# Two local-attention stages whose five engine queues are each laid out anew, as one sequence over three half-layers

## The chip, the cores and the metric

The kernel runs on the 8 cores of one Trainium2 chip. Every core runs the same program on its own sequence (512 tokens of 128 features) with all weights; no data passes between cores. The metric is the device time of the slowest core in microseconds (us). Engines: PE does matrix products, DVE and ACT do elementwise work and read PE's results out of PSUM, POOL does elementwise work in SBUF alone, SP issues the DMAs. Each works off its own queue in order and waits on semaphores.

## The reference, cut to what matters

Eight blocks follow one another, each between two layer norms. The change touches blocks two and four, stacks of local-attention layers: `L0_ffn` with 6 layers, 16 heads and windows of 32 tokens, and `L1_ffn` with 2 layers, 8 heads and windows of 64. One layer:

```python
h = shift_token(x)                       # half of the features come from the token before
q, k, v = split(h @ Wqkv, 3)             # per head, 64 wide
q = l2norm(q) * qs;  k = l2norm(k) * ksc # norm over a head's 64 features
q = q * cos * scale + rotate_half(q) * sin * scale
k = k * cos / scale + rotate_half(k) * sin / scale
sim = where(mask, -max, einsum(q, k) * 8.0)  # own window and the one before, causal
x = x + (softmax(sim) @ v) @ Wo
h = layernorm(shift_token(x)) * lg + lb
a, g = split(h @ W1 + b1, 2)
x = x + (a * gelu(g)) @ W2 + b2
```

## The kernel before, in words

Both stages are built by `local_layers`. A layer's 512 tokens are done in two halves of 256; a *half-layer* is numbered `i` (12 in the first stage, 4 in the second), `i // NC` is its layer. Its steps, with the engine and the name of the helper function that issues them:

- PE `turn_input` transposes the half's input; ACT `keep_input` and DVE `rest_of_input` write it to SBUF as a rounded part and its rest (`hT`).
- PE `project(i, u)`, u = 0 to 3: q (even u) and k (odd u) of a tile of 128 tokens, three passes of 512 columns per 512 outputs, into PSUM banks 0/1 or 2/3. ACT `square`, DVE `norms`, ACT `root` (square root) and DVE `over_length` (reciprocal) give the inverse lengths; DVE `rotate` gives the two rotary products; POOL `rotated` adds them and `unit` multiplies by the inverse length. PE `turn_unit` transposes the result, ACT `keep_turned` keeps it (`qT`, `kT`).
- PE `scores(i, n)`: a block of 8 heads, into the same banks 0/1 (even n) or 2/3 (odd n). DVE `maximum`, ACT `exponent` (8 instructions), DVE `sums`, POOL `weigh` (before the change an unnamed loop) make probabilities; PE `turn_probs` transposes them, ACT `keep_probs` keeps them (`pT`).
- PE `project_values(i, m)`: v, piece by piece through the one bank 7; DVE `keep_values` copies each out (`va`). PE `weigh_values(i, n)` makes the attention output, ACT `keep_out` keeps it (`aoT`).
- PE `mix_heads`, DVE `add_attention`, PE `shift_tokens`, DVE `moments`, ACT `deviation`, DVE `normalise`, PE `turn_normed`, ACT `keep_normed` (`hnT`), PE `gate_and_up(i, c)`, ACT `gelu`, DVE `hidden`, PE `down`, DVE `add_mlp` (`y`): the second half of the layer, in banks 6 and 7.
- Once per layer ACT `upper_part` and POOL `split` cut the next layer's projection weights into a rounded part and its rest, and POOL `tables` scales the rotary tables.

The first stage has 8 pieces of v, 4 blocks of scores and 16-head tiles (`HG == 2`); the second has 4 pieces, 2 blocks and 8-head tiles (`HG == 1`).

Nothing is scheduled by a tool at run time: each engine's queue is the order in which its function (`pool`, `act`, `dve`, `pe`) calls these helpers. Before, each has a loop over `i` in which the second half of half-layer `i - 1` is written between the steps of the first half of `i`, and the projections of `i + 1` follow at the end. A helper waits for its inputs and, where it writes to a PSUM bank or a buffer that is used over again, for the reader before it; which one that is follows from the fixed order and stands in the helper. ACT holds the tables of one set of functions at a time; exponential, square root and GELU each need another load (`ACT_TABLE_LOAD` in the trace). Before, only the GELU table is called for ahead of its use, by a one-column activation (`early`).

Of the kernel before, what the change touches and what calls it, by code (L numbers as in the profile page):

```python
# [669 lines left out]
def local_layers(nc, C, plan, start, name, H, DEPTH, WIN):  # L670
# [18 lines left out]
    step_of = [min(m // 2, NU - 2) + 1 for m in range(PIECES)]  # L689
# [32 lines left out]
    early = S.sb("early", [P, 1])  # L722
# [26 lines left out]
    def pool(eng):  # L749
# [20 lines left out]
        def split(l, x):  # L770
# [10 lines left out]
        def rotated(i, u):  # L781
# [3 lines left out]
        def unit(i, u):  # L785

# [6 lines left out]
        for i in range(CHUNKS):  # L793
            for u in range(U):
                rotated(i, u)
                unit(i, u)
            for n in range(NU):
                eng.wait_ge(*V.at(i, "rec", n))
                nc.gpsimd.tensor_tensor(pr[:, n % 4], pr[:, n % 4],  # L799
                                        rec[:, n % 4, :].unsqueeze(2).to_broadcast([P, 8, NK]),  # L800
                                        ALU.mult).then_inc(*G(i, "probs", n))
                if (i + 1) % NC == 0 and i + 1 < CHUNKS:
                    if n == NU - 2:
                        split((i + 1) // NC, 0)
                        tables((i + 1) // NC)
                    if n == NU - 1:
                        split((i + 1) // NC, 1)
                        split((i + 1) // NC, 2)

    def act(eng):  # L810
        def keep_input(i):

# [6 lines left out]
        def square(i, u):  # L819
            eng.wait_ge(*PE.at(i, "qk", u))  # L820
            if u >= 2:
                eng.wait_ge(*V.at(i, "n2sum", u - 2))
# [4 lines left out]
        def root(i, u):  # L827

# [3 lines left out]
        def keep_turned(i, u):  # L832
# [23 lines left out]
        def keep_out(i, n):  # L856
# [5 lines left out]
        def deviation(i):  # L862
# [3 lines left out]
        def keep_normed(i):  # L866
# [6 lines left out]
        def gelu(i, c):  # L873
# [1617 lines left out]
```

## Time and profile before

| | us |
|---|---|
| median of 3 runs | 1387.45 (1378.77 to 1402.62) |
| the profiled execution | 1390.11 |
| its span on the slowest core, first to last instruction | 1388.3 |
| first stage, first `turn_input` to last `y`: 139.66 to 815.08 | 675.42 |
| second stage, likewise: 911.93 to 1101.47 | 189.54 |

The page of the profile tells the slowest core, core 7; the spans of the eight cores lie between 1370.3 and 1388.3 us. The two stages are 62% of the span. Times inside are counted from the span's start.

### The profile page before, as it was taken

How to read it: one execution, taken by the hardware profiler on the slowest of the kernel's cores; microseconds unless marked ns; L12 is line 12 of the kernel's file. 1: busy time of each engine (PE TensorE's matmuls, PEld its weight loads, DVE VectorE, ACT ScalarE, POOL GpSimd, SP SyncE). 2: the span in 40 equal slices, each digit the busy share in tenths (PEclk: the TensorE clock that was granted, in tenths of full speed). 3: DMA queues.
4: the chain of work that ended last, by engine and by line, in shares of the span. 5: the costliest groups of instructions: out<-in, count | busy, mean ns of one | idle time of the engine just before them, and what ended most of it. 6: DMA issues, size and time to landing. Idle time of an engine off the chain costs nothing. (4 is left out here: it accounts for less than half of the span.)

```text
span 1388.3 us, 21680 instructions; the slowest of 8 cores (1370.3 to 1388.3 us)
## 1 busy us (share of the span) xinstructions
PE 1043.6 (75%) x8521; PEld 785.0 (57%) x8521; DVE 825.0 (59%) x1707; ACT 627.7 (45%) x1396; POOL 560.4 (40%) x414
## 2 busy tenths in 40 slices
PE   5995577878888878787878769957666786776852
PEld 4774455656666657566556555635444564564632
DVE  3663666666656566665575455345454248768967
ACT  3542446645555555654664627533544252122221
POOL 1441535635724635545555205443422124439100
PEclk9998789988777799898998989966899798888975
DMA  6001100110110100100000030010000210000000
GB/s 198 1 1 35 48 1 1 49 31 1 49 32 1 48 32 2 48 32 1 1 1 1 2 130 1 9 52 1 1 1 1 66 68 0 17 1 0 1 0 8
DMA packets 4613, 33.91 MB, mean 24 GB/s; under 512 B 416, under 2 KB 1440, under 8 KB 2080
## 3 DMA queue, kind: packets, MB, share of 16 engines
q1 hardware_dynamic: 4512, 32.51, 7.0%
q8 instruction: 69, 1.13, 0.3%
q14 instruction: 32, 0.26, 0.1%
HBM read 32.25 MB, written 0.26 MB: 23 GB/s over the span
## 5 line engine op out<-in xcount | busy, mean ns | idle before, releaser
L1127 PE MATMUL ps<-l0ffn_wqkv_upper,l0ffn_hT 128*96 128x512 f32 (+1 forms) x384 | 148.6, 472 | 87.1 <-DVE l0ffn_va L1027 42.1
L799 POOL TENSOR_TENSOR l0ffn_pr<-l0ffn_pr,l0ffn_rec 128x768 f32<-128x768 f32 x48 | 70.5, 1469 | 232.4 <-DVE l0ffn_rec L1022 232.4
L1127 PEld LDWEIGHTS ps<-l0ffn_wqkv_upper,l0ffn_hT 128*96 128x96 f32 (+1 forms) x384 | 65.6, 202 | 127.0 <-issue 76.0
L783 POOL TENSOR_TENSOR l0ffn_rq<-l0ffn_rq,l0ffn_r 128x1024 f32<-128x1024 f32 x48 | 114.4, 2384 | 50.6 <-DVE l0ffn_r L1002 50.6
L790 POOL TENSOR_TENSOR l0ffn_rq<-l0ffn_rq,l0ffn_rn 128x1024 f32<-128x1024 f32 x48 | 91.3, 1902 | 40.7 <-DVE l0ffn_rn L1011 37.8
L846 ACT ACTIVATE l0ffn_pr<-ps,l0ffn_negmax 128x96 f32<-128x96 f32 x384 | 94.6, 374 | 19.1 <-DVE l0ffn_negmax L1015 18.9
L853 ACT ACTIVATE l0ffn_pT<-ps 96x1024 f32<-96x1024 f32 x48 | 49.0, 1022 | 89.4 <-PE ps L1193 89.4
L824 ACT ACTIVATE l0ffn_squares<-ps 128x512 f32<-128x512 f32 x96 | 52.0, 594 | 82.3 <-PE ps L1127 82.3
L1027 DVE COPY l0ffn_va<-ps 96x512 f32<-96x512 f32 x96 | 65.7, 684 | 37.5 <-PE ps L1127 36.6
L983 DVE TENSOR_REDUCE l0ffn_n_or_least<-l0ffn_squares 128x16 f32<-128x1024 f32 x48 | 57.1, 1190 | 49.9 <-ACT l0ffn_squares L824 49.9
L1127 PE MATMUL ps<-l0ffn_wqkv_lower,l0ffn_hT 128*128 128x512 f32 (+1 forms) x192 | 86.5, 451 | 0.0
L1211 PE MATMUL ps<-l0ffn_pT,l0ffn_va 96*64 96x64 f32 x1536 | 64.4, 246 | 22.0 <-ACT l0ffn_norm L830 19.5
L1211 PEld LDWEIGHTS ps<-l0ffn_pT,l0ffn_va 96*64 96x64 f32 x1536 | 57.5, 158 | 39.6 <-ACT l0ffn_norm L830 24.1
L284 PE MATMUL ps<-ones,ident 128*128 128x128 f32 x288 | 44.8, 330 | 24.2 <-DVE bn_st L231 24.2
L1193 PE MATMUL ps<-ident,l0ffn_pr 128*96 128x128 f32 x384 | 61.3, 312 | 0.1
L1002 DVE TENSOR_TENSOR l0ffn_r<-ps,l0ffn_tables_scaled 128x512 f32<-128x512 f32 x96 | 61.3, 680 | 0.0
L1162 PE MATMUL ps<-ident,l0ffn_rq 128*128 128x128 f32 x384 | 57.5, 299 | 3.2 <-POOL l0ffn_rq L790 2.0
L996 DVE TENSOR_TENSOR l0ffn_rq<-ps,l0ffn_tables_scaled 128x1024 f32<-128x1024 f32 x48 | 57.8, 1203 | 0.4
L284 PEld LDWEIGHTS ps<-ones,ident 128*128 128x128 f32 x288 | 43.5, 243 | 25.3 <-issue 25.3
L1015 DVE TENSOR_REDUCE l0ffn_negmax<-ps 128x8 f32<-128x768 f32 x48 | 45.9, 955 | 17.5 <-PE ps L1183 17.5
L454 POOL TENSOR_TENSOR l0attn_pr<-l0attn_pr,l0attn_rec 128x512 f32<-128x512 f32 x32 | 33.3, 1040 | 54.3 <-DVE l0attn_rec L537 54.3
L1193 PEld LDWEIGHTS ps<-ident,l0ffn_pr 128*96 128x96 f32 x384 | 50.2, 145 | 8.3 <-issue 1.7
(461 smaller groups left out, 2628.5 us busy)
## 6 DMA issues: line engine op xcount, KB each, us to landing
weights<-in_l0ffn_qkv SPq DMA_DIRECT2D x6, 1600.0 KB, 7.9
weights<-in_l0ffn_rest SPq DMA_DIRECT2D x6, 1049.0 KB, 6.2
weights<-in_l2ffn SPq DMA_DIRECT2D x1, 2288.0 KB, 11.1
weights<-in_l3attn SPq DMA_DIRECT2D x1, 2209.0 KB, 16.7
weights<-in_l2attn SPq DMA_DIRECT2D x1, 1990.0 KB, 7.7
weights<-in_l0attn SPq DMA_DIRECT2D x1, 1712.0 KB, 10.5
weights<-in_l1ffn_qkv SPq DMA_DIRECT2D x2, 832.0 KB, 11.4
weights<-in_l1ffn_rest SPq DMA_DIRECT2D x2, 793.0 KB, 12.2
```

Of the source, the lines that this page charges most:

```text
L284: nc.tensor.matmul(C.ps[:, 0, 0:P], C.ident[:, :], C.ones[:, :], start=True, stop=True)
L783: nc.gpsimd.tensor_tensor(rq[:, u], rq[:, u], r2[:, u % 2], ALU.add).then_inc(*G(i, "rot", u))
L790: nc.gpsimd.tensor_tensor(v, v, rn[:, u % 2, :].unsqueeze(2).to_broadcast([P, H, E]), ALU.mult).then_inc(*G(i, "unit", u))
L799: nc.gpsimd.tensor_tensor(pr[:, n % 4], pr[:, n % 4], rec[:, n % 4, :].unsqueeze(2).to_broadcast([P, 8, NK]), ALU.mult).then_inc(*G(i, "pr ...
L846: nc.scalar.activation(pr[:, n % 4, h, :], score(n)[:, h // 4, h % 4, :], ACT.Exp, bias=nm[:, n % 4, h:h + 1]).then_inc(*A(i, "exp", n, h))
L996: nc.vector.tensor_tensor(dst, banks, cs.unsqueeze(1).to_broadcast([P, H, E]), ALU.mult).then_inc(*V(i, "cos", u))
L1002: last = nc.vector.tensor_tensor(dst[:, :, a:a + E // 2], banks[:, :, b:b + E // 2], sn[:, a:a + E // 2].unsqueeze(1).to_broadcast([P, H, ...
L1027: nc.vector.tensor_copy(va[0:NK, j, hf * 512:(hf + 1) * 512], C.bank(7, NK)).then_inc(*V(i, "va", m))
L1127: product = nc.tensor.matmul(out, hT[:, part, at:at + n], w[:, col:col + 512], start=(k == 0), stop=(k == 2))
L1162: product = nc.tensor.transpose(ps[:, 4 + c // 4, c % 4 * P:(c % 4 + 1) * P], rq[:, u, c * P:(c + 1) * P], C.ident[:, :])
L1193: product = nc.tensor.transpose(ps[0:NK, 4 + h // 4, h % 4 * P:(h % 4 + 1) * P], pr[:, n % 4, h, :], C.ident[:, :])
L1211: product = nc.tensor.matmul(ps[r:r + 64, 6, o:o + BQ], va[0:NK, 2 * t + b, v:v + E], pT[0:NK, n % 2, h % 2 * 4 + h // 2, b * BQ:(b + 1) * ...
```

## The change

The four loops are replaced by straight sequences, one for each kind of stage, repeated per half-layer. In the first stage's sequence one turn holds the end of half-layer `i`, the middle of `i + 1` and the beginning of `i + 2`; in the second stage it holds two half-layers at a time on PE. The order within a turn is new on every engine: score blocks go 1, 0, 3, 2 and v pieces 3, 2, 1, 0, 7, 6, 5, 4 in the first stage, and `rotate` can stand ahead of `norms`. The waits for a reused bank or buffer are no longer in the helpers but are given at the call (`past(...)`), where the order doesn't already imply them. ACT calls for each table ahead of its use (`fetch`): 5 loads per half-layer in the first stage where there were 3, and 3 in the second as before. Operations and their shapes are the same otherwise; SP's queue is the same.

```diff
...
+    def past(results, i, *name):
+
+        return results.at(i, *name) if there(i) else None
+
+    def hold(eng, after):
+
+        for point in after:
+            if point:
+                eng.wait_ge(*point)
...
+        def fetch(i, k, function):
+
+            nc.scalar.activation(early[:, k:k + 1], C.ones[:, 0:1], function).then_inc(*A(i, "early", k))
...
+        if HG == 2:
+            for i in range(-1, CHUNKS + 0):
+                if there(i):
+                    root(i, 2)
+                    fetch(i, 0, ACT.Exp)
+                    keep_probs(i, 1)
+                if turns(i):
+                    upper_part((i + 1) // NC, 0)
+                if there(i):
+                    keep_turned(i, 3)
+                    keep_out(i, 1)
+                    keep_turned(i, 2)
+                if there(i + 1):
+                    keep_input(i + 1)
+                if there(i):
+                    exponent(i, 3)
                     keep_probs(i, 0)
...
+                    exponent(i, 2)
+                    fetch(i, 1, ACT.Sqrt)
+                if there(i + 1):
+                    square(i + 1, 1)
+                if there(i):
+                    keep_out(i, 0)
+                    keep_probs(i, 3)
+                if there(i + 1):
+                    square(i + 1, 0)
+                if there(i):
+                    keep_out(i, 3)
+                    keep_probs(i, 2)
+                if there(i + 1):
+                    root(i + 1, 1)
+                if there(i):
+                    keep_out(i, 2)
+                if there(i + 1):
+                    square(i + 1, 3)
+                    root(i + 1, 0)
+                if turns(i + 1):
+                    upper_part((i + 2) // NC, 1)
+                if turns(i):
+                    upper_part((i + 1) // NC, 2)
+                if there(i + 1):
+                    keep_turned(i + 1, 1)
+                    root(i + 1, 3)
+                if there(i):
+                    deviation(i)
+                    fetch(i, 2, ACT.Gelu)
+                if there(i + 1):
+                    square(i + 1, 2)
+                if there(i):
+                    keep_normed(i)
+                    gelu(i, 2)
+                if there(i + 1):
+                    keep_turned(i + 1, 0)
+                if there(i):
+                    gelu(i, 1)
+                    gelu(i, 0)
+                    fetch(i, 3, ACT.Exp)
+                if there(i + 1):
+                    exponent(i + 1, 1)
+                    exponent(i + 1, 0)
+                    fetch(i + 1, 4, ACT.Sqrt)
...
+                    root(i + 1, 3)
+                    fetch(i + 1, 0, ACT.Gelu)
+                if turns(i):
+                    upper_part((i + 1) // NC, 2)
+                if there(i + 1):
+                    keep_turned(i + 1, 2)
+                if there(i):
+                    keep_normed(i)
+                    gelu(i, 0)
+                    gelu(i, 1)
+                if there(i + 1):
+                    keep_turned(i + 1, 3)
+                if there(i):
+                    gelu(i, 2)
+                    fetch(i, 1, ACT.Exp)
+                if there(i + 1):
+                    exponent(i + 1, 0)
+                if there(i + 2):
+                    keep_input(i + 2)
+                if there(i + 1):
+                    exponent(i + 1, 1)
+                    fetch(i + 1, 2, ACT.Sqrt)
+                if there(i + 2):
+                    square(i + 2, 0)
+                if there(i + 1):
...
-        def project(i, u):
+        def project(i, u, *after):
+            hold(eng, after)
             t, x = u // 2, u % 2
             at = WIN + tile(i, t) * P
             have_split(i // NC, x)
             eng.wait_ge(*V.at(i, "hT", 1))
-            if u >= 2:
-                eng.wait_ge(*V.at(i, "sin", u - 2))
-            elif i >= 1:
-                eng.wait_ge(*A.at(i - 1, "exp", NU - 2 + u, 7))
...
+        if HG == 2:
+            for i in range(-2, CHUNKS + 0):
+                if there(i):
+                    project_values(i, 6, past(V, i, "va", 7))
+                    scores(i, 2)
                     turn_probs(i, 0)
...
+                    project_values(i, 5, past(V, i, "va", 6))
+                if there(i + 1):
+                    project(i + 1, 1, past(A, i, "exp", 3, 7))
+                if there(i):
+                    weigh_values(i, 0)
+                    project_values(i, 4, past(V, i, "va", 5))
+                    turn_probs(i, 3)
+                if there(i + 1):
+                    project(i + 1, 0, past(A, i, "exp", 2, 7))
+                if there(i):
+                    weigh_values(i, 3)
+                    turn_probs(i, 2)
+                    mix_heads(i, 0, past(V, i, "va", 4))
+                    weigh_values(i, 2)
+                if there(i + 1):
+                    project(i + 1, 3, past(V, i + 1, "sin", 1))
+                if there(i):
+                    mix_heads(i, 1)
+                if there(i + 1):
+                    turn_unit(i + 1, 1)
+                if there(i):
+                    shift_tokens(i)
+                if there(i + 1):
+                    project(i + 1, 2, past(V, i + 1, "sin", 0))
+                if there(i):
+                    turn_normed(i)
+                if there(i + 1):
+                    turn_unit(i + 1, 0, past(A, i + 1, "qkT", 1))
+                if there(i):
+                    gate_and_up(i, 2)
+                    gate_and_up(i, 1)
+                    gate_and_up(i, 0, past(V, i, "hid", 2))
+                if there(i + 1):
+                    scores(i + 1, 1, past(V, i + 1, "sin", 3))
+                    scores(i + 1, 0, past(V, i + 1, "sin", 2))
+                    project_values(i + 1, 3, past(V, i, "hid", 0))
+                if there(i):
+                    down(i)
+                if there(i + 1):
+                    project_values(i + 1, 2, past(V, i + 1, "va", 3))
+                    turn_probs(i + 1, 1)
+                    project_values(i + 1, 1, past(V, i + 1, "va", 2))
+                    turn_unit(i + 1, 3, past(A, i + 1, "pT", 1))
+                    weigh_values(i + 1, 1, past(V, i, "y"))
+                    project_values(i + 1, 0, past(V, i + 1, "va", 1))
+                    turn_unit(i + 1, 2, past(A, i + 1, "qkT", 3))
+                if there(i + 2):
+                    turn_input(i + 2, past(A, i + 1, "aoT", 1))
+                if there(i + 1):
+                    project_values(i + 1, 7, past(V, i + 1, "va", 0))
+                    scores(i + 1, 3)
...
```

First place: PE in the first stage, half-layer 2, where the v pieces stand (`l0ffn_wqkv_...` with 96 rows are v pieces, two rows each; `l0ffn_pr` is `turn_probs`, `y` is `turn_input`). Before:

```order
L1193 MATMUL ps<-ident,l0ffn_pr 96x128 x8
L1127 MATMUL ps<-l0ffn_wqkv_upper,l0ffn_hT 96x512 x2
L1127 MATMUL ps<-l0ffn_wqkv_lower,l0ffn_hT 96x512
L1127 MATMUL ps<-l0ffn_wqkv_upper,l0ffn_hT 96x512 x2
L1127 MATMUL ps<-l0ffn_wqkv_lower,l0ffn_hT 96x512
L1127 MATMUL ps<-l0ffn_wqkv_upper,l0ffn_hT 96x512 x2
L1127 MATMUL ps<-l0ffn_wqkv_lower,l0ffn_hT 96x512
L1193 MATMUL ps<-ident,l0ffn_pr 96x128 x8
L1121 MATMUL ps<-ident,y 128x128 x2
```

After (`l0ffn_hid` is `down` of the half-layer before, `l0ffn_rq` is `turn_unit`, `l0ffn_va` is `weigh_values`):

```order
L1297 MATMUL ps<-l0ffn_wqkv_upper,l0ffn_hT 96x512 x2
L1297 MATMUL ps<-l0ffn_wqkv_lower,l0ffn_hT 96x512
L1421 MATMUL ps<-weights,l0ffn_hid 128x128 x6
L1297 MATMUL ps<-l0ffn_wqkv_upper,l0ffn_hT 96x512 x2
L1297 MATMUL ps<-l0ffn_wqkv_lower,l0ffn_hT 96x512
L1356 MATMUL ps<-ident,l0ffn_pr 96x128 x8
L1297 MATMUL ps<-l0ffn_wqkv_upper,l0ffn_hT 96x512 x2
L1297 MATMUL ps<-l0ffn_wqkv_lower,l0ffn_hT 96x512
L1324 MATMUL ps<-ident,l0ffn_rq 128x128 x8
L1369 MATMUL ps<-l0ffn_pT,l0ffn_va 64x64 x16
```

Pieces that stood back to back now have another step of PE between each two.

Second place: ACT in the first stage, around GELU and the first exponentials (`bn_rs` is `deviation`, `l0ffn_hnT` `keep_normed`, `l0ffn_ge` `gelu`, `l0ffn_pr` `exponent`, `l0ffn_qT` and `l0ffn_kT` `keep_turned`). Before:

```order
L864 ACTIVATE bn_rs<-bn_mv,eps 128x2
L910 ACT_TABLE_LOAD
L910 ACTIVATE l0ffn_early<-ones 128x1
L870 ACTIVATE l0ffn_hnT<-ps,weights 128x256
L876 ACTIVATE l0ffn_ge<-ps,weights 128x256 x2
L838 ACTIVATE l0ffn_qT<-ps 128x8x128
L876 ACTIVATE l0ffn_ge<-ps,weights 85x256
L846 ACT_TABLE_LOAD
L846 ACTIVATE l0ffn_pr<-ps,l0ffn_negmax 128x96 x8
L838 ACTIVATE l0ffn_kT<-ps 128x8x128
```

After:

```order
L917 ACTIVATE bn_rs<-bn_mv,eps 128x2
L943 ACT_TABLE_LOAD
L943 ACTIVATE l0ffn_early<-ones 128x1
L877 ACTIVATE l0ffn_squares<-ps 128x512 x2
L924 ACTIVATE l0ffn_hnT<-ps,weights 128x256
L931 ACTIVATE l0ffn_ge<-ps,weights 85x256
L892 ACTIVATE l0ffn_qT<-ps 128x8x128
L931 ACTIVATE l0ffn_ge<-ps,weights 128x256 x2
L943 ACT_TABLE_LOAD
L943 ACTIVATE l0ffn_early<-ones 128x1
L898 ACTIVATE l0ffn_pr<-ps,l0ffn_negmax 128x96 x16
L943 ACT_TABLE_LOAD
```

Two blocks of exponentials now stand together, with a table load on either side; no `kT` copy stands between them.

Third place: ACT in the second stage, the same stretch (`l1ffn_hT` is `keep_input` of the half-layer after). Before:

```order
L876 ACTIVATE l1ffn_ge<-ps,weights 128x256 x2
L838 ACTIVATE l1ffn_qT<-ps 128x4x128
L876 ACTIVATE l1ffn_ge<-ps,weights 85x256
L846 ACT_TABLE_LOAD
L846 ACTIVATE l1ffn_pr<-ps,l1ffn_negmax 128x128 x8
L838 ACTIVATE l1ffn_kT<-ps 128x4x128
L846 ACTIVATE l1ffn_pr<-ps,l1ffn_negmax 128x128 x8
```

After:

```order
L931 ACTIVATE l1ffn_ge<-ps,weights 128x256 x2
L892 ACTIVATE l1ffn_kT<-ps 128x4x128
L931 ACTIVATE l1ffn_ge<-ps,weights 85x256
L943 ACT_TABLE_LOAD
L943 ACTIVATE l1ffn_early<-ones 128x1
L898 ACTIVATE l1ffn_pr<-ps,l1ffn_negmax 128x128 x8
L870 ACTIVATE l1ffn_hT<-ps 64x256 x2
L898 ACTIVATE l1ffn_pr<-ps,l1ffn_negmax 128x128 x8
```

The second `kT` copy moved from behind the first exponentials to ahead of the table load.

## Rows read from the trace of the kernel before

**Rows 1.** The page's first line.

```profile
span 1388.3 us, 21680 instructions; the slowest of 8 cores (1370.3 to 1388.3 us)
```

**Rows 2.** Busy time by stretch, first stage, core 7: start to first y, and on.

```profile
core 7: us, PE busy (x) PEld busy (x) DVE busy (x) ACT busy (x) POOL busy (x), PEclk, DMA share, GB/s
139.66:226.14 86.48, 62.99 (x571) 47.62 (x571) 54.96 (x89) 41.93 (x94) 40.78 (x20) 0.83 0.06 20
226.14:276.64 50.50, 39.16 (x443) 29.93 (x442) 33.53 (x58) 32.50 (x71) 32.85 (x21) 1.00 0.12 34
226.14:772.07 545.93, 442.77 (x4421) 339.69 (x4420) 335.92 (x580) 310.74 (x686) 278.82 (x165) 0.87 0.07 21
```

**Rows 3.** PE in time order, half-layer 1 to 2 (start, duration, line, count [idle before <-releaser]).

```profile
228.00 0.50 PE L1177 MATMUL ps<-l0ffn_mask,ident_bf 128*128 128x384 bf16 x2
...
229.25 0.70 PE L1127 MATMUL ps<-l0ffn_wqkv_upper,l0ffn_hT 128*96 128x512 f32 x2
...
231.08 0.68 PE L1127 MATMUL ps<-l0ffn_wqkv_upper,l0ffn_hT 128*96 128x512 f32 x2 [0.90 <-DVE l0ffn_va L1027]
...
243.00 0.70 PE L1127 MATMUL ps<-l0ffn_wqkv_upper,l0ffn_hT 128*128 128x512 f32 x2 [2.52 <-POOL l0ffn_tables_scaled L767]
...
248.06 0.73 PE L1127 MATMUL ps<-l0ffn_wqkv_upper,l0ffn_hT 128*128 128x512 f32 x2 [0.26 <-POOL l0ffn_wqkv_lower L774]
...
249.65 1.15 PE L1211 MATMUL ps<-l0ffn_pT,l0ffn_va 96*64 96x64 f32 x32
...
258.58 1.03 PE L1162 MATMUL ps<-ident,l0ffn_rq 128*128 128x128 f32 x8
259.45 3.74 PE L1221 MATMUL ps<-weights,l0ffn_aoT 128*128 128x128 f32 x32
...
265.17 0.49 PE L1230 MATMUL ps<-l0ffn_yb,ident 128*128 128x128 f32 x2 [1.11 <-DVE l0ffn_yb L1031]
...
269.36 1.99 PE L1247 MATMUL ps<-l0ffn_hnT,weights 128*128 128x256 f32 x8
```

**Rows 4.** ACT in time order, the same half-layer.

```profile
230.38 1.97 ACT L846 ACTIVATE l0ffn_pr<-ps,l0ffn_negmax 128x96 f32<-128x96 f32 x8 [0.70 <-DVE l0ffn_negmax L1015]
...
251.85 1.02 ACT L853 ACTIVATE l0ffn_pT<-ps 96x1024 f32<-96x1024 f32 x1 [1.01 <-PE ps L1193]
252.89 1.28 ACT L830 ACT_TABLE_LOAD   x1
254.19 0.22 ACT L830 ACTIVATE l0ffn_norm<-l0ffn_n 128x16 f32<-128x16 f32 x1
254.31 0.58 ACT L859 ACTIVATE l0ffn_aoT<-ps 128x512 f32<-128x512 f32 x1
...
258.77 1.09 ACT L824 ACTIVATE l0ffn_squares<-ps 128x512 f32<-128x512 f32 x2 [1.96 <-PE ps L1127]
...
266.89 0.30 ACT L864 ACTIVATE bn_rs<-bn_mv,eps 128x2 f32<-128x2 f32 x1 [1.77 <-DVE bn_mv L1040]
...
268.50 0.20 ACT L910 ACTIVATE l0ffn_early<-ones 128x1 f32<-128x1 f32 x1
268.74 0.57 ACT L870 ACTIVATE l0ffn_hnT<-ps,weights 128x256 f32<-128x256 f32 x1
```

**Rows 5.** DVE in time order, the same half-layer.

```profile
233.22 0.96 DVE L1015 TENSOR_REDUCE l0ffn_negmax<-ps 128x8 f32<-128x768 f32 x1 [0.51 <-PE ps L1183]
...
271.04 0.48 DVE L1053 SCALAR_TENSOR_TENSOR l0ffn_hid<-ps,weights,l0ffn_ge 128x256 f32<-128x256 f32 x1 [2.02 <-ACT l0ffn_ge L876]
```

**Rows 6.** The page's costliest groups: DVE's copies of v, | busy, mean ns | idle before.

```profile
L1027 DVE COPY l0ffn_va<-ps 96x512 f32<-96x512 f32 x96 | 65.7, 684 | 37.5 <-PE ps L1127 36.6
```

**Rows 7.** Busy time by stretch, the second stage's third half-layer.

```profile
1027.18:1068.00 40.82, 26.87 (x240) 20.42 (x238) 21.19 (x48) 19.66 (x45) 13.00 (x10) 0.92 0.00 1
```

**Rows 8.** PE in time order, second stage: ahead of a block of scores.

```profile
978.63 1.01 PE L1177 MATMUL ps<-l1ffn_mask,ident_bf 128*128 128x512 bf16 x2 [4.17 <-ACT l1ffn_kT L838]
```

**Rows 9.** A stretch of the first stage at another granted clock.

```profile
318.60:350.60 32.00, 24.40 (x227) 17.18 (x228) 17.94 (x35) 20.95 (x50) 14.11 (x13) 0.81 0.00 1
```

More of the change, by code:

```diff
@@ L731, in loaded, with there, turns @@
         return C.loaded[f"{name}_{pack}"], 16
+    def there(i):
+        return 0 <= i < CHUNKS
+    def turns(i):
+        return there(i) and i % NC == NC - 1 and i + 1 < CHUNKS
+    def past(results, i, *name):
[4 more added lines that the diff above has]
+                eng.wait_ge(*point)
     def score(n):
@@ L768, in tables, with split @@
                                             sc[:, :, b:b + E // 2], ALU.mult).then_inc(*G(l, "table", x, a))
-        def split(l, x):
+        def split(l, x, *after):
+            hold(eng, after)
             at = slice(x * INNER, (x + 1) * INNER)
@@ L791, in unit, with weigh @@
                                     ALU.mult).then_inc(*G(i, "unit", u))
[L793 to L808, printed above, removed]
+        def weigh(i, n, *after):
+            hold(eng, after)
+            eng.wait_ge(*V.at(i, "rec", n))
+            nc.gpsimd.tensor_tensor(pr[:, n % 4], pr[:, n % 4],
+                                    rec[:, n % 4, :].unsqueeze(2).to_broadcast([P, 8, NK]),
+                                    ALU.mult).then_inc(*G(i, "probs", n))
@@ L810, in act, with keep_input @@
     def act(eng):
-        def keep_input(i):
+        def keep_input(i, *after):
+            hold(eng, after)
             at = WIN + i % NC * TC
@@ L1048, in normalise, with hidden @@
                                         ALU.subtract, ALU.mult).then_inc(*V(i, "normed", t))
-        def hidden(i, c):
+        def hidden(i, c, *after):
+            hold(eng, after)
             m, cols = hid_rows[c], layers[i // NC]["cols"]
@@ L1116, in pe, with turn_input @@
     def pe(eng):
-        def turn_input(i):
+        def turn_input(i, *after):
+            hold(eng, after)
             if i >= NC:
@@ L1187, in scores, with turn_probs @@
             product.then_inc(*PE(i, "S", n))
-        def turn_probs(i, n):
+        def turn_probs(i, n, *after):
+            hold(eng, after)
             eng.wait_ge(*G.at(i, "probs", n))
-            eng.wait_ge(*(A.at(i, "pT", n - 1) if n >= 1 else A.at(i, "qkT", U - 1)))
             for h in range(8):
@@ L1214, in weigh_values, with mix_heads @@
             product.then_inc(*PE(i, "O", n))
-        def mix_heads(i, t):
+        def mix_heads(i, t, *after):
+            hold(eng, after)
             wo = layers[i // NC]["wo"]
             eng.wait_ge(*loaded(f"rest_{i // NC}"))
-            eng.wait_ge(*A.at(i, "aoT", NU - 1))
+            for n in range(t * HG, (t + 1) * HG):
+                eng.wait_ge(*A.at(i, "aoT", n))
             for c in range(CH):
@@ L1249, in gate_and_up, with down @@
             product.then_inc(*PE(i, "gate_up", c))
-        def down(i):
+        def down(i, *after):
+            hold(eng, after)
             w2 = layers[i // NC]["w2"]
-            eng.wait_ge(*V.at(i, "hid", HC - 1))
+            for c in range(HC):
+                eng.wait_ge(*V.at(i, "hid", c))
             for t in range(CT):
```

561 lines of the change are left out of this document (311 added, 250 removed).

## The prediction

> **What bounds the kernel now.** The page's first line gives a span of 1388.3 us for the slowest core [rows 1]; the execution itself took 1390.1, so 1.8 lies outside, and the median of the runs, 1387.45, is 0.2% lower. My sum is made against 1390.1. I read busy time by stretch first, because the two stages the change touches repeat one pattern. In the first stage one half-layer takes (772.07 - 226.14) / 10 = 54.6 us [rows 2]. PE is busy 44.3 of them, DVE 33.6, ACT 31.1, POOL 27.9 (the same row over 10). So no engine is full, though PE is nearest. One half-layer ran wholly at PE's upper clock (granted 1.00): 50.5 us, PE busy 39.2, idle 11.3 [rows 2]. Then PE in time order, to see what the idle time waits for. It is made of many waits, each one a step written behind something of another engine that was not ready: 0.90 us behind DVE's copy of a v piece wherever two pieces stand in a row, 2.52 between a half-layer's input and its first projection, 1.11 ahead of the token shift [rows 3]. The second stage is worse: 40.8 us a half-layer with PE busy 26.9 at a granted clock of 0.92 [rows 7]. Its longest wait, 4.17 us ahead of a block of scores, is for a copy of kT [rows 8], which ACT has written behind a table load and eight exponentials (third place of the order). These are waits of order, not of work. That is what this change rewrites, so the question is which waits the new order has.
>
> **The change part by part.** *First stage, one turn of the new order.* PE's work stays 39.2 us at full clock. DVE stays at 33.5. ACT gets two more table loads and four more one-column activations: 2 x 1.28 + 4 x 0.20 = 3.4 on top of 32.5 [rows 2, 4], so 35.9. POOL keeps 32.9 in half-layers that prepare the next layer. All are under PE's 39.2, so the period is at least that, and it is longer only by the waits that the order leaves on PE. I followed the calls of one turn through the four queues, each at the duration of its row, and noted who is last at each step. With p the older half-layer and c the younger, the chain that closes on itself is:
>
> A. PE: v piece 6, scores 2, turn_probs 0 of p: 0.9 + 1.25 + 0.9 = 3.05. (Scores from one start to the next, 228.00 to 229.25; a v piece ends 0.90 before 231.08; eight transposes take 258.58 to 259.45.) [rows 3]
> B. ACT: keep_probs 0, exponent 2, the square root's table, square 1 of c, keep_out 0, keep_probs 3: 1.02 + 1.97 + 1.48 + 1.09 + 0.58 + 1.02 = 7.16 [rows 4].
> C. PE: weigh_values 3, turn_probs 2, mix_heads 0, weigh_values 2, project 3 of c, mix_heads 1, turn_unit 1 of c: 1.1 + 0.9 + 1.8 + 1.1 + 1.6 + 1.8 + 0.9 = 9.2 (a projection is 248.06 to 249.65, both mix_heads 259.45 to about 263.0) [rows 3].
> D. PE and DVE: token shift and moments, start of the one to start of the deviation: 266.89 - 265.17 = 1.72 [rows 3, 4].
> E. ACT: deviation, GELU's table, square 2 of c, keep_normed: 0.30 + 1.48 + 1.09 + 0.57 = 3.44 [rows 4].
> F. gate_and_up 2, its GELU and its hidden: start to start 271.04 - 269.36 = 1.68, and 0.48 = 2.16 [rows 3, 5].
> G. PE gate_and_up 0, scores 1 of c, DVE maximum 1: 1.0 + 1.25 + 0.96 = 3.2 [rows 3, 5].
> H. ACT: exponent 1, exponent 0, the square root's table, a root, the exponential's table, keep_probs 1: 2 x 1.97 + 2 x 1.48 + 0.22 + 1.02 = 8.1 [rows 4].
> I. PE: turn_unit 3, weigh_values 1, v piece 0, turn_unit 2, turn_input (a third of eight transposes, 0.3), v piece 7, scores 3: 0.9 + 1.1 + 0.9 + 0.9 + 0.3 + 0.9 + 1.25 = 6.25; then A again.
>
> The sum is 44.3. A hand-over costs (0.90 - 0.684) / 2 = 0.11 [rows 3, 6]; some eight that no row above contains make 0.8: **45.1 us at full clock**, 5.4 less than the 50.5. PE's idle time becomes 45.1 - 39.2 = 5.9 in pieces of at most about 1.3, where the longest was 2.52. What happens to the single waits: the v pieces' 0.90 goes where another step of PE stands between (first place of the order); the input is transposed a good half turn ahead of its projection; in their place ACT's table loads, 4 x 1.48 = 5.9 of the chain, are now late. The two added loads cost their 3.0 in B and H, since PE's next step is queued behind them; they are already in the sum.
>
> Other queues that the steps pass: POOL's splits and tables for the next layer (10 us more in every second turn [rows 2]) stand behind unit 2 and between two weigh calls and end, in my walk, 1 to 5 us before PE or DVE want them; cover gone, that costs up to those 10 us in every second half-layer, 5 a turn. ACT's three rounded copies stand where ACT waits for PE; nothing, or 1.1 us each if that cover is gone. The loads of SP start when the last split is done, more than half a turn before use; nothing. The waits given at the call are the same dependences as before: nothing, both ways.
>
> *The loop over layers.* Half-layer i + 2 needs y of i. From the first turn_input to the first y it takes 86.5 us now [rows 2]; two turns have to hold that, so the period can't be under 43.2. 45.1 is above it.
>
> *The clock.* The stage's mean is 0.87 now [rows 2]; the one half-layer at 1.00 had the same waits, so these alone don't hold it down. With the waits shorter I take 0.95, nearer to 1.00 than to 0.87. PE's share of the chain is 3.05 + 9.2 + 0.8 + 1.0 + 2.25 + 6.25 = 22.6, so 0.95 adds 22.6 x 0.053 = 1.2: 46.3 a turn (45.1 at 1.00, 48.5 at 0.87). Ten turns: 10 x (54.6 - 46.3) = **83 saved** (61 to 95).
>
> *Filling and draining.* The first 86.5 us have one half-layer alone for 40 of them; turn by turn I get about 78: 8 saved (0 to 12). The last interval, 815.08 - 772.07 = 43.0, becomes about 35: 8 saved (0 to 10).
>
> *Second stage.* The same walk leaves PE idle 4 of the 14.0 us per half-layer [rows 7]: the 4.17 for kT goes, four v pieces in a row become pieces with steps between, the input comes early. 26.9 + 4 = 31 against 40.8, three times: 30. The first and last stretches, by the same waits met once: 12. **42 saved** (20, if half of them come back under other names, to 60, if all idle time but 4 goes in filling too).
>
> Sum: 83 + 8 + 8 + 42 = 141; 1390.1 - 141 = **1249**. With every bound: 1390.1 - 177 = 1213 to 1390.1 - 81 = 1309.
>
> *A rule weighed.* The row of ACT shows a table load of 1.28 that starts 0.02 after the step before it ends, and the next activation 1.30 after the load's start [rows 4]. The Trainium skill ("ScalarE: Activation LUTs", "What ACT_TABLE_LOAD costs") adds a drain of about 1.38 to each switch, 2.66 in all. By that the chain's four loads would make a turn 5.5 longer and the gain 55 smaller; the trace doesn't agree, there is no such gap in this row.
>
> **The rivals.**
> *The clock gives it back.* In one stretch of 32 us core 7 had a granted clock of 0.81 with PE as busy as elsewhere [rows 9]. A denser PE on all cores may hold that all along. Then a turn is 45.1 + 22.6 x 0.235 = 50.4 and ten save 42; with 16 for the ends and 36 for the second stage, 1390 - 94 = 1296. For it: it already happens at a lower density. Against: most of the stage ran at 1.00 between its falls. The Trainium skill ("TensorE: Matmul & The Clock Gate", "Seeing it yourself") has such a rule: from three cores of a die with dense matmuls on, the die's PE clock falls to 13/16 while the load lasts. The 0.81 of the row agrees.
> *Some queue couples more tightly than my walk.* One step placed a little too early in an in-order queue stops all behind it, in every turn. Taken at the best half-layer of now, 50.5 to 54.6 a turn, the first stage gives 0 to 41, the second 20 to 42, the ends 0 to 16: 1291 to 1370, middle 1335. For it: three half-layers share each queue, and PE has 37 steps a turn with some 20 waits. Against: every wait I found has its price in the chain.
> *Slower: PE's clock at its lower level.* If waits that are spread evenly kept PE at 1.2 GHz, a turn would be 45.1 + 22.6 = 67.7, ten would lose 131, and with nothing from the second stage the time is 1521. It decides where 45.1 + 22.6 (1/c - 1) passes 54.6: a mean granted clock c of 0.70. Against: the stage has 0.87 with longer waits.
> *The overlap does not come about*, the loop over layers taking over 2 x 54.6 = 109 us: against the 86.5 it would need 23 us of new waits; I give it nothing of its own beside the second rival.
>
> **How the numbers follow.** Forecast (1213 to 1280, 1249 likeliest) 0.67; clock at 0.81 0.20, a third of it above 1309; tight queues 0.10, two thirds above 1309; slower 0.03. 1213 to 1312 leaves out some 0.05 below and 0.15 above. A difference of 2%, 28 us, is about what can be told from none. Faster by more (under 1362): 0.67 + 0.20 + 0.06 = 0.93. Within it 0.04, slower 0.03.
>
> **What would show it.** After: first-stage intervals between y's of 45 to 48 us; PE busy over 85% in them; no 0.9 us waits for v copies in a row; ACT's waits short, its table loads ahead of PE's remaining waits; second stage about 147 us; granted clock of the stage at 0.95 or more. The forecast is wrong if the interval stays above 50 with the clock at 1.00 (a queue), or if the clock is near 0.81 (the first rival).

## The result and the profile after

The changed kernel takes 1227.63 us (median), the kernel before 1385.38 in the same comparison: a ratio of 0.888, interval 0.884 to 0.891. Ratios here and below are to the kernel before, with a 95% interval, and count fast runs alone; a median can also hold a run of a slower state, in which the cores of one die show a lower clock and a longer time. The prediction said 1249, 1213 to 1312. The profiled execution took 1228.94, its slowest core (6) 1227.1. Its page's first line and its busy time by stretch, cut as before at the ends of y, answer to [rows 1, 2, 7]. The stretches are, in the first stage, start to first y, ten half-layers and the last y, and in the second stage the third half-layer; the columns are those of [rows 2]:

```profile
span 1227.1 us, 21673 instructions; the slowest of 8 cores (1208.8 to 1227.1 us)
```

```profile
138.85:217.78 78.93, 60.62 (x568) 44.88 (x569) 56.58 (x94) 48.59 (x110) 39.82 (x20) 0.85 0.06 22
217.78:656.62 438.84, 387.99 (x4422) 301.06 (x4421) 326.69 (x581) 337.05 (x745) 278.14 (x166) 1.00 0.08 26
656.62:692.65 36.03, 26.36 (x318) 20.20 (x316) 12.80 (x26) 20.64 (x40) 6.70 (x5) 1.00 0.01 2
...
872.80:899.50 26.70, 22.97 (x238) 17.91 (x238) 20.94 (x50) 19.41 (x46) 13.01 (x10) 1.00 0.01 2
```

The ten half-layers take 43.9 us each, at a granted clock of 1.00 throughout, where they took 54.6 at 0.87. PE is busy 38.8 of them. The sum over the stretches of the two slowest cores: first stage 675.4 to 553.8, saving 121.6; second stage 189.5 to 135.6, saving 53.9; what lies around them 523.3 to 537.7, losing 14.3.

PE in time order over one turn of the new order, the places that answer to [rows 3] (start, duration, line, count, idle before). L1324 is turn_unit, L1369 weigh_values, L1390 the token shift, L1401 turn_normed, L1409 gate_and_up, L1297 a projection or a v piece:

```profile
307.63 1.09 PE L1324 MATMUL ps<-ident,l0ffn_rq 128*128 128x128 f32 x8 [1.24 <-ACT l0ffn_pT L904]
...
313.92 0.70 PE L1297 MATMUL ps<-l0ffn_wqkv_upper,l0ffn_hT 128*96 128x512 f32 x2
...
323.82 1.15 PE L1369 MATMUL ps<-l0ffn_pT,l0ffn_va 96*64 96x64 f32 x32 [0.53 <-ACT l0ffn_pT L904]
...
332.95 0.39 PE L1390 MATMUL ps<-l0ffn_yb,ident 128*128 128x128 f32 x2
...
336.09 0.44 PE L1401 MATMUL ps<-ident,nb 128*128 128x128 f32 x2 [0.91 <-DVE nb L1157]
...
338.07 1.96 PE L1409 MATMUL ps<-l0ffn_hnT,weights 128*85 128x256 f32 x8 [0.67 <-ACT l0ffn_hnT L924]
340.24 1.13 PE L1409 MATMUL ps<-l0ffn_hnT,weights 128*128 128x256 f32 x4 [0.21 <-DVE l0ffn_hid L1164]
341.20 0.49 PE L1340 MATMUL ps<-l0ffn_mask,ident_bf 128*128 128x384 bf16 x2
...
344.38 0.71 PE L1297 MATMUL ps<-l0ffn_wqkv_upper,l0ffn_hT 128*96 128x512 f32 x2 [0.49 <-DVE l0ffn_hid L1164]
...
347.37 0.70 PE L1297 MATMUL ps<-l0ffn_wqkv_upper,l0ffn_hT 128*96 128x512 f32 x2 [0.71 <-DVE l0ffn_va L1133]
```

Nearly all of PE's idle time in the turn, 4.98 of 5.09, is in these waits and one of 0.22; the longest is 1.24. ACT at the same turn, steps B, E and H of the chain, with the table loads that answer to [rows 4] (L943 is the fetch, L898 exponent, L904 keep_probs, L917 the deviation):

```profile
315.05 1.96 ACT L898 ACTIVATE l0ffn_pr<-ps,l0ffn_negmax 128x96 f32<-128x96 f32 x8 [1.77 <-DVE l0ffn_negmax L1119]
317.05 1.02 ACT L904 ACTIVATE l0ffn_pT<-ps 96x1024 f32<-96x1024 f32 x1
317.97 1.92 ACT L898 ACTIVATE l0ffn_pr<-ps,l0ffn_negmax 128x96 f32<-128x96 f32 x8
319.91 1.28 ACT L943 ACT_TABLE_LOAD   x1
321.21 0.20 ACT L943 ACTIVATE l0ffn_early<-ones 128x1 f32<-128x1 f32 x1
...
334.77 0.30 ACT L917 ACTIVATE bn_rs<-bn_mv,eps 128x2 f32<-128x2 f32 x1 [0.40 <-DVE bn_mv L1149]
335.09 1.28 ACT L943 ACT_TABLE_LOAD   x1
...
343.57 3.82 ACT L898 ACTIVATE l0ffn_pr<-ps,l0ffn_negmax 128x96 f32<-128x96 f32 x16 [0.18 <-DVE l0ffn_negmax L1119]
347.41 1.28 ACT L943 ACT_TABLE_LOAD   x1
...
349.03 1.28 ACT L943 ACT_TABLE_LOAD   x1
```

Each step of the chain can be read from one start to the next; the turn that follows begins 43.86 later. So the measured column adds up to the period by itself; what it tests is each step against its sum of rows:

| step | from, to (start of) | predicted | measured |
|---|---|---|---|
| A | 313.92 v piece 6, 317.05 keep_probs 0 | 3.05 | 3.13 |
| B | to 323.82 weigh_values 3 | 7.16 | 6.77 |
| C | to 332.95 token shift | 9.2 | 9.13 |
| D | to 334.77 deviation | 1.72 | 1.82 |
| E | to 338.07 gate_and_up 2 | 3.44 | 3.30 |
| F | to 340.24 gate_and_up 0 | 2.16 | 2.17 |
| G | to 343.57 exponent 1 | 3.2 | 3.33 |
| H | to 307.63 + 43.86 turn_unit 3 | 8.1 | 7.92 |
| I | 307.63 to 313.92 | 6.25 | 6.29 |
| sum | | 44.3 + 0.8 | 43.86 |

Step A has a twin that the walk didn't name: exponent 3, which had waited for DVE's maximum, ends at 315.05 + 1.96 = 317.01, just ahead of keep_probs 0. So a shorter A alone should give next to nothing, which wasn't tried.

### The profile page after: what moved, and what is told of

Same layout as the page of the kernel before. It is cut to its first block and busy times, and to the rows that moved or that the text cites. A ratio compares the mean times of both kernels' runs of the same rounds, so it can differ in the third digit from the quotient of the medians.

```text
span 1227.1 us, 21673 instructions; the slowest of 8 cores (1208.8 to 1227.1 us)
## 1 busy us (share of the span) xinstructions
PE 979.7 (80%) x8504; PEld 740.2 (60%) x8521; DVE 819.1 (67%) x1707; ACT 664.6 (54%) x1479; POOL 557.2 (45%) x414
## 5 line engine op out<-in xcount | busy, mean ns | idle before, releaser
L1297 PE MATMUL ps<-l0ffn_wqkv_upper,l0ffn_hT 128*96 128x512 f32 (+1 forms) x384 | 134.2, 431 | 21.0 <-DVE l0ffn_va L1133 8.7
L898 ACT ACTIVATE l0ffn_pr<-ps,l0ffn_negmax 128x96 f32<-128x96 f32 x384 | 92.6, 369 | 26.1 <-DVE l0ffn_negmax L1119 26.0
L1133 DVE COPY l0ffn_va<-ps 96x512 f32<-96x512 f32 x96 | 64.0, 667 | 54.3 <-PE ps L1297 54.0
L943 ACT ACT_TABLE_LOAD x72 | 92.4, 1283 | 1.3
L1297 PEld LDWEIGHTS ps<-l0ffn_wqkv_upper,l0ffn_hT 128*96 128x96 f32 (+1 forms) x384 | 59.1, 180 | 38.4 <-DVE l0ffn_va L1133 11.6
L1297 PE MATMUL ps<-l0ffn_wqkv_lower,l0ffn_hT 128*128 128x512 f32 (+1 forms) x192 | 77.0, 401 | 0.0
L1324 PE MATMUL ps<-ident,l0ffn_rq 128*128 128x128 f32 x384 | 51.3, 277 | 19.2 <-ACT l0ffn_pT L904 13.7
L1369 PE MATMUL ps<-l0ffn_pT,l0ffn_va 96*64 96x64 f32 x1536 | 55.3, 225 | 8.0 <-ACT l0ffn_pT L904 8.0
L1369 PEld LDWEIGHTS ps<-l0ffn_pT,l0ffn_va 96*64 96x64 f32 x1536 | 48.7, 138 | 20.8 <-ACT l0ffn_pT L904 13.4
L1324 PEld LDWEIGHTS ps<-ident,l0ffn_rq 128*128 128x128 f32 x384 | 43.7, 142 | 27.7 <-ACT l0ffn_pT L904 19.3
L227 ACT ACTIVATE bn_ve<-bn_mv,eps 128x4 f32<-128x4 f32 x16 | 4.8, 297 | 93.8 <-DVE bn_mv L235 93.8
```

Source lines behind the costliest of these rows:

```text
L898: nc.scalar.activation(pr[:, n % 4, h, :], score(n)[:, h // 4, h % 4, :], ACT.Exp, bias=nm[:, n % 4, h:h + 1]).then_inc(*A(i, "exp", n, h))
L943: nc.scalar.activation(early[:, k:k + 1], C.ones[:, 0:1], function).then_inc(*A(i, "early", k))
L1133: nc.vector.tensor_copy(va[0:NK, j, hf * 512:(hf + 1) * 512], C.bank(7, NK)).then_inc(*V(i, "va", m))
L1297: product = nc.tensor.matmul(out, hT[:, part, at:at + n], w[:, col:col + 512], start=(k == 0), stop=(k == 2))
L1324: product = nc.tensor.transpose(ps[:, 4 + c // 4, c % 4 * P:(c % 4 + 1) * P], rq[:, u, c * P:(c + 1) * P], C.ident[:, :])
L1369: product = nc.tensor.matmul(ps[r:r + 64, 6, o:o + BQ], va[0:NK, 2 * t + b, v:v + E], pT[0:NK, n % 2, h % 2 * 4 + h // 2, b * BQ:(b + 1) * ...
```

## The experiments

**The two stages apart.** In each kernel one stage keeps the function of the kernel before:

```diff
-    return local_layers(nc, C, plan, start, "l1ffn", HEADS1, DEPTH1, WIN1)
+    return local_layers_before(nc, C, plan, start, "l1ffn", HEADS1, DEPTH1, WIN1)
```

and the same on "l0ffn" in the other kernel.

> The new order in the first stage only; the second stage keeps the order of before. Theory 1 (the parts add up on an undisturbed core, and one core or another loses some 15 us to its clock in either kernel): on core 0, whose clock was not lowered, the first stage shrinks by 102 us (657 to 555), so the time is 1385 - 102 = 1283. Theory 2 (the first stage of the slowest core, 675 to 554, is what counts, and the 14 us that the last stages lose is a price of the denser second stage): 1385 - 121 = 1264. Both: y to y 43.9 us in the first stage at a granted clock of 1.00, the second stage as before, 190 us.

> The new order in the second stage only. Theory 1 (parts add up on an undisturbed core): core 0's second stage goes from about 192 to 134, so 1385 - 58 = 1327. Theory 2 (the last stages pay for the denser second stage with their clock): 1385 - 54 + 14 = 1345. Both: y to y 26.7 us there at a clock of 1.00, the first stage at 53 to 54.6 us a half-layer as before.

The first stage alone gives 1281.92, ratio 0.925 (0.919 to 0.930); the second alone 1325.86, ratio 0.957 (0.951 to 0.964). Theory 1 said 1283 and 1327, theory 2 1264 and 1345. Both lie within 2 us of theory 1, and theory 2's numbers lie outside the intervals. The parts add up: by the ratios 7.5 + 4.3 = 11.8% against 11.2% for both at once, within the intervals. Core 0 of the kernel before took 657 for the first stage where core 7 took 675.4; so of the 121.6 that the slowest core shows there, some 18 go with the 0.81 of [rows 9], which only cores 6 and 7 had in that stage. And the second stage doesn't make the last stages longer by its own density.

**A copy on the chain and off it.** Two copies that nothing reads, on ACT, in two places:

```diff
                     fetch(i, 0, ACT.Exp)
+                    copy_spare(i, 2)
                     keep_probs(i, 1)
```

```diff
                     root(i + 1, 1)
+                    copy_spare(i + 1, 2)
                 if there(i):
                     keep_out(i, 2)
```

> The changed kernel with two copies more on ACT in each turn of the first stage (128x768 each, near 0.8 us by the 1.05 us of a 128x1024 copy, 1.7 with the hand-over between them), just ahead of keep_probs 1, which is step H of the chain. Nothing reads them. Theory (the walked chain A to I is the period): each turn grows by the whole 1.7 us, 43.85 to 45.5, and the time by 11 to 12 times that, near 20 us. Rival (the period is set by PE's work and the hand-overs of its queue, ACT has 10 us free in a turn): nothing, under 3 us in all.

> The same two copies, but between root 1 and keep_out 2, where ACT waited 1.75 us for PE and 0.99 again a step later. Theory (walked chain): nothing, the turn stays at 43.9 and the time within 2 us. Rival (any ACT time counts, since the queues are coupled tightly): as on the chain, 1.7 us a turn and near 20 us.

Off the chain, busy time by stretch shows a turn of 43.84 with ACT 1.5 us busier than in the changed kernel (35.82 against 34.28 in the same turn; the changed kernel's line stands first):

```profile
305.83:349.69 43.86, 38.77 (x444) 30.11 (x443) 32.67 (x60) 34.28 (x76) 32.83 (x22) 1.00 0.12 36
306.05:349.89 43.84, 38.82 (x444) 30.09 (x443) 32.66 (x59) 35.82 (x78) 32.80 (x22) 1.00 0.10 36
```

The rival, that any ACT time counts, is out: 1222.77, ratio 0.884 (0.879 to 0.889). That is 5 us less than the changed kernel, where a difference within 2 was expected: two of the four runs took 1227 to 1228 as the changed kernel did, the other two 1218, with no core behind the rest at the end. On the chain the time is 1252.51, ratio 0.906 (0.902 to 0.911), 25 more than the changed kernel. Two turns of it by stretch, and PE's wait ahead of turn_unit 3 in each:

```profile
267.56:313.35 45.79, 39.03 (x444) 30.13 (x443) 32.66 (x59) 34.87 (x77) 22.78 (x13) 1.00 0.09 26
313.35:360.29 46.94, 40.26 (x444) 31.22 (x443) 32.67 (x60) 35.82 (x78) 32.79 (x22) 0.96 0.12 34
```

```profile
270.95 1.09 PE L1334 MATMUL ps<-ident,l0ffn_rq 128*128 128x128 f32 x8 [2.83 <-ACT l0ffn_pT L905]
...
316.75 1.26 PE L1334 MATMUL ps<-ident,l0ffn_rq 128*128 128x128 f32 x8 [2.84 <-ACT l0ffn_pT L905]
```

PE's wait grew by 1.59, nearly all of the 1.70 that the copies took, and three of the ten turns are 45.4 to 45.8: the walked chain. The other seven are 46.9 to 48.1, which no theory said. There the granted clock falls about the end of that wait, to PE's lower level (0.50, 1.2 GHz), here from 317 to 321:

```profile
315.00:317.00 2.00, 0.25 (x2) 0.25 (x3) 0.00 (x0) 2.00 (x3) 2.00 (x2) 1.00 0.00 0
317.00:319.00 2.00, 2.00 (x28) 1.68 (x28) 0.00 (x0) 1.60 (x2) 2.00 (x2) 0.64 0.00 0
319.00:321.00 2.00, 2.00 (x21) 1.58 (x18) 0.00 (x0) 0.67 (x2) 2.00 (x2) 0.51 0.00 0
321.00:323.00 2.00, 2.00 (x15) 1.44 (x13) 0.69 (x1) 0.81 (x1) 2.00 (x4) 1.00 0.00 0
```

One such fall costs 46.95 - 45.45 = 1.5 us. It is what the order of before had in most half-layers: 50.5 at 1.00, and more at 0.87. On core 0 of that kernel, which had no stretch at 0.81, the clock fell sixteen times in the ten half-layers. Nine of these falls begin within 2 us of the end of a wait of 1.83 us ahead of weigh_values, four by one of 2.3 to 2.5, and three by the third wait of 0.87 to 0.90 within some 8 us, where v pieces stand in a row. One of the nine, by PE in time order and by stretch:

```profile
520.15 1.84 PE L1211 MATMUL ps<-l0ffn_pT,l0ffn_va 96*64 96x64 f32 x32 [1.83 <-ACT l0ffn_norm L830]
```

```profile
520.40:527.10 6.70, 6.47 (x48) 5.63 (x45) 5.43 (x9) 2.60 (x6) 6.32 (x4) 0.50 0.01 2
```

**The same copies apart.** One stays ahead of keep_probs 1, the other stands ahead of square 1:

```diff
                     fetch(i, 1, ACT.Sqrt)
+                    copy_spare(i, 1)
                 if there(i + 1):
                     square(i + 1, 1)
```

> The two copies of 0.8 us put in two places of the chain: one ahead of keep_probs 1 (H), one behind the square root's table ahead of square 1 (B). PE is idle as long per turn as with both in one place, but its longest wait is 2.1 us instead of 2.83. Theory (what PE's clock falls behind is the single long wait): every turn takes 43.85 + 1.6 = 45.45 at a granted clock of 1.00. Rival (it is PE's idle time per turn): most turns take 46.95 at 0.96, as with the copies in one place.

The time is 1245.47 (one run). Five of ten turns are near 45.3 at 1.00, as the theory said; the other five are 46.9 at 0.96:

```profile
311.23:358.09 46.86, 40.32 (x444) 31.32 (x443) 32.66 (x59) 35.74 (x78) 32.78 (x22) 0.96 0.11 35
358.09:403.38 45.29, 38.74 (x444) 30.10 (x443) 32.66 (x60) 34.79 (x77) 22.83 (x13) 1.00 0.09 27
```

The fall again comes behind the wait ahead of turn_unit 3, now 1.97 us, with waits of 0.49 and 0.73 in the 8 us before it. So the theory of the single long wait holds in half of the turns, and its rival, idle time per turn, does no better. What stands is the order of the runs. On all eight cores together the clock fell in none of 80 turns with a longest wait of 1.24, in 40 of 80 with 1.97 and in 51 of 80 with 2.83 (in seven of ten on the core shown). In the last two kernels no core has two turns without a fall in a row.

Why turns with the same waits differ stays open, but it is not the preparation of a layer. The two turns of the copies on the chain shown above do differ in that (POOL busy 22.78 and 32.79), and on that core all five preparing turns fell. On core 0 of the same run it is the other way about in the second and the third turn:

```profile
266.13:313.49 47.36, 40.61 (x444) 31.37 (x443) 32.68 (x59) 34.88 (x77) 22.80 (x13) 0.96 0.08 29
313.49:358.94 45.45, 38.81 (x444) 30.10 (x443) 32.67 (x59) 35.81 (x78) 32.81 (x22) 1.00 0.10 35
```

**The table loads.** Left out altogether, and moved:

```diff
+    def FUNCTION(one):
+        return ACT.Identity if HG == 2 else one
...
-                nc.scalar.activation(pr[:, n % 4, h, :], score(n)[:, h // 4, h % 4, :], ACT.Exp,
+                nc.scalar.activation(pr[:, n % 4, h, :], score(n)[:, h // 4, h % 4, :], FUNCTION(ACT.Exp),
...
         def fetch(i, k, function):
+            if HG == 2:
+                return
```

> Leaves out the first stage's exponentials, square roots and GELU: each is an Identity in its place, with the same operands, so ACT loads no table there (no fetch either); the values are others. Theory (four loads of 1.48 on the chain): the waits of PE behind them go, 1.24, 0.67 and 0.53 us; PE's 38.8 and its other waits (0.91, 0.72, 0.48, 0.21, 0.22) remain, so the turn falls from 43.85 to about 41.3, and not by the whole 5.9 us. Rival (loads lie beside other work): 43.85.

```diff
-                    fetch(i, 0, ACT.Exp)
                     keep_probs(i, 1)
...
                     keep_input(i + 1)
                 if there(i):
+                    fetch(i, 0, ACT.Exp)
                     exponent(i, 3)
```

> One move in the changed kernel: the load of the exponential's table behind keep_input, where ACT waits 1.77 us for a maximum, instead of ahead of keep_probs 1 (step H of the chain). Theory: PE's wait of 1.24 ahead of turn_unit 3 goes down to that for POOL's probabilities, near 0.2: the turn 42.7 to 42.9. Rival (the load is not what PE waits for): 43.85.

```diff
                     exponent(i, 2)
-                    fetch(i, 1, ACT.Sqrt)
...
                     keep_probs(i, 3)
+                    fetch(i, 1, ACT.Sqrt)
...
                     fetch(i, 2, ACT.Gelu)
+                    keep_normed(i)
                 if there(i + 1):
                     square(i + 1, 2)
                 if there(i):
-                    keep_normed(i)
                     gelu(i, 2)
...
-                if there(i):
-                    turn_normed(i)
                 if there(i + 1):
                     turn_unit(i + 1, 0, past(A, i + 1, "qkT", 1))
                 if there(i):
+                    turn_normed(i)
                     gate_and_up(i, 2)
```

> That move, and two more: the square root's table behind keep_probs 3 (step B, PE's wait of 0.53), and in E keep_normed ahead of square 2 on ACT with turn_unit 0 ahead of turn_normed on PE (its waits of 0.91 and 0.67 become one of about 0.7). Theory (chain): the turn 41.3 to 41.8, twelve of them 24 to 30 us, the time near 1200 at a clock of 1.00. Rival (other queues are as near, so that what one wait gives the next takes): 42.7, near 1214.

Busy time by stretch of one turn: without any load, with one load moved, and with the three moves.

```profile
301.06:342.56 41.50, 38.54 (x444) 30.10 (x443) 32.56 (x59) 27.51 (x66) 32.84 (x22) 1.00 0.12 35
```

```profile
305.28:348.20 42.92, 38.77 (x444) 30.11 (x443) 32.65 (x59) 34.39 (x76) 32.84 (x22) 1.00 0.11 39
```

```profile
301.68:343.19 41.51, 38.71 (x444) 30.16 (x443) 32.76 (x60) 34.38 (x76) 32.84 (x22) 1.00 0.10 29
```

All loads out: 41.5 (1200.53 in all, one run, with other values), not 37.9 as the 5.9 of four loads would make it, since PE is then 93% busy and waits for other things. One move: 42.9 (1206.71, one run), so PE had waited 0.9 us of a turn for a table that nobody needed yet. Three moves, two of them of loads and one of other steps: 41.5 too, with all five loads in the turn; the rival of other queues, 42.7, is out. PE's waits in the second and the third of these kernels, over 340 us (total, times, longest; L1133 is a copy of v), show which went: with the first move that ahead of turn_unit 3 (L1324) is at 0.3 where it was 1.24, with the other two those ahead of turn_normed (L1401) and of weigh_values (L1369) are gone:

```profile
PE ps L1401 <- DVE nb L1157: 7.2, 8, 0.9
PE ps L1297 <- DVE l0ffn_va L1133: 5.8, 8, 0.7
PE ps L1409 <- ACT l0ffn_hnT L924: 5.3, 8, 0.7
PE ps L1369 <- ACT l0ffn_pT L904: 4.2, 8, 0.5
...
PE ps L1324 <- ACT l0ffn_pT L904: 2.5, 8, 0.3
```

```profile
PE ps L1409 <- ACT l0ffn_hnT L924: 5.7, 8, 0.7
PE ps L1297 <- DVE l0ffn_va L1133: 5.7, 8, 0.7
PE ps L1297 <- DVE l0ffn_hid L1164: 3.9, 8, 0.5
PE ps L1324 <- ACT l0ffn_pT L904: 2.8, 9, 0.3
```

With the three moves the kernel takes 1197.03, ratio 0.864 (0.859 to 0.870): 2.5% under the changed kernel, and the best of all that ran.

## Why the prediction held, and where it was off

**What bounds it, and the chain: right, but for one bound.** Waits of order went, and the chain A to I is the period: nine steps within 0.4 us of their rows each, a copy on it counts, a copy off it does not. (Four queues were laid out anew; SP's is the same.) Its terms came to 45.1, 1.24 too long. The table divides that: ACT's steps B, E and H are 0.7 shorter than their rows added up, since its instructions overlap by 0.1 (above, 317.05 + 1.02 ends behind the next start, 317.97), and the other six are 0.3 longer, where 0.8 stood for hand-overs. Of the single waits, two ahead of v pieces are left, 0.71 and 0.49; the longest of all, 1.24, is behind the two tables of H, as walked, and the piece of at most about 1.3 that was forecast. The cover of POOL's splits held: nine of the ten turns take 43.8 to 43.9, whether they prepare a layer or not, and the second 44.2. The bound of 43.2 by the loop over layers was too high: it came from the 86.5 of the old order, the new one takes 78.9 from the first turn_input to the first y, and with the three moves a turn takes 41.5.

**PE's clock: the term that failed.** "These alone don't hold it down", the prediction said of the waits, from one half-layer at 1.00, and took 0.95. It was 1.00 on every core, and the turn of 43.86 lies under the 45.1 that was given as its lower bound. The copies on the chain show why one half-layer was no evidence: the same wait of 2.83 is followed by a fall in one turn and by none in another. So the waits of the old order did cost clock in most half-layers, the 1.83 ahead of weigh_values more often than the 2.52 of [rows 3], and even those of 0.87 where they stood in a row; with a longest wait of 1.24 the falls are gone too. In the sum: ten turns saved 107.1 where 83 stood; 12 of the difference is the clock, 12 the chain's own 1.24.

But the 54.6 a half-layer that the sum starts from are core 7's, with its stretch at 0.81. On core 0 the ten half-layers of the kernel before took 529.9, so 91 were saved there, and 16 of the 107.1 are a loss of core 7 that was in the base of the forecast:

```profile
225.30:755.20 529.90, 426.31 (x4421) 327.62 (x4420) 335.21 (x580) 310.72 (x686) 279.19 (x165) 0.92 0.07 22
```

**Filling and draining: right.** 86.48 to 78.93 is 7.6, 43.01 to 36.03 is 7.0, where 8 and 8 stood.

**Second stage: the idle time right, the work too large.** PE is idle 26.70 - 22.97 = 3.7 of a half-layer, where 4 stood. But 26.9 of work was taken from a row at 0.92 [rows 7], and at 1.00 it is 23.0. By stretch the stage went from 71.9 to 55.1, 43.4 to 27.3, 40.8 to 26.7 and 33.5 to 26.6. The two half-layers in the middle saved 16.1 and 14.1 where 10 stood for each, 4 of it the work; the first stretch saved 16.8 and the last 6.9. Three half-layers at 4 us would be 12, as much as the difference between 42 and 53.9, but the stretches don't divide it so evenly. The wait of 4.17 ahead of scores for kT [rows 8] is down to one of 0.73 in the whole stage; the longest for that copy is now 1.17 to 1.18, ahead of the next transposes:

```profile
889.48 0.66 PE L1324 MATMUL ps<-ident,l1ffn_rq 128*128 128x128 f32 x4 [1.17 <-ACT l1ffn_kT L892]
```

**Outside the stages: a loss that no step had.** The code of the four blocks behind the second stage is the same, and they took 14.2 longer on the slowest core. The clock by stretch of core 0, and of core 6, which lost it:

```profile
1026.00:1126.00 100.00, 78.55 (x392) 56.83 (x391) 78.52 (x164) 22.55 (x38) 64.05 (x56) 0.88 0.00 1
```

```profile
1026.00:1126.00 100.00, 78.06 (x334) 55.49 (x333) 71.16 (x164) 20.90 (x36) 63.16 (x57) 0.75 0.01 3
```

Core 6's 0.75 is the mean of longer stretches at 0.81 and of falls to 0.50; one stretch at 0.81, a little earlier:

```profile
940.00:980.00 40.00, 34.20 (x167) 26.09 (x166) 18.96 (x23) 18.52 (x28) 11.30 (x4) 0.81 0.05 18
```

Core 0 ends at 1209.5, core 6 at 1227.1. In the kernel before it was cores 6 and 7 that lost clock this way, in the first stage [rows 9]; they end at 1382.0 and 1388.3, the other six at 1370.3 to 1374.3. The slowest core sets the time, so in these two executions each kernel pays it once. It is no fixed price: of the ten kernels' profiled executions only four show it, these two, the one without loads and the one with three moves. What picks the cores and the moment wasn't tried.

In sum: the ten turns gained 24 and the second stage 12 more than forecast, 14 were lost elsewhere, the ends gained 1.5 less and what lies between 0.1: 1249 - 20 = 1229, the profiled execution. That it came so near is in part luck: the 14 that core 6 lost later were no step of the forecast, and without them the time would have been near 1215, at the edge of the range.

**The rivals.** *The clock gives it back:* not in these stages. All eight cores ran the ten half-layers at 1.00 with PE 88% busy. By the rule named with this rival (the Trainium skill, "TensorE: Matmul & The Clock Gate", "Seeing it yourself") three dense cores of a die should have brought 13/16; these rows don't agree. The 0.81 above is that level, but on cores 2, 3, 6 and 7 and not on a whole die, and in blocks where PE is less busy. *A tight queue:* no; the copy off the chain cost nothing. *PE's lower level:* its mechanism exists (0.50 behind the 2.84 us wait), but the new order's turns, with waits of at most 1.24, show none of it on any core.

**The rule weighed.** A table load takes 1.28 and starts 0.02 after the step before it; the next activation starts 1.29 to 1.30 after it, five times a turn. Without loads the turn shrinks by 2.36, and moving two loads and turning two pairs of other steps round gives the same. A price of 2.66 for each of four (the Trainium skill, "ScalarE: Activation LUTs", "What ACT_TABLE_LOAD costs") would have made the turn 5.5 us longer than the walk; it was 1.2 shorter.

## What to carry to other kernels

When an order is rewritten, walk the one chain that closes on itself through the queues, each step at a duration from a row at the clock you expect afterwards, and ask of each table load on it whether ACT has an idle place a few steps later. Removing a wait of PE can pay twice, since the clock may have fallen behind it; a single stretch at full clock doesn't show that it doesn't. Test a chain with a copy that nothing reads, once on it and once beside it.

## What the runs showed of the hardware

The same wait of PE, 2.83 and 2.84 us, with the same steps of PE around it, was followed by 4 us at 1.2 GHz in one turn and by none in the other. And eight cores held 1.00 for 439 us with PE 88% busy, while four of them were at 0.75 to 0.76 later, with PE 76 to 81% busy.
